# A graph network's preparation: order check and counts at the landing of the destinations, node statistics under the fetch of tiles, second round of turns inside the first pass

### What is the reference?

```python
edge_index = jnp.stack([src, dst])
h = jnp.maximum(_layernorm(x, axis=-1), 0.0)
x = x + _L0_gnn_ref(h, edge_index, edge_weight, ...)   # weighted sum of h[src] over the edges of dst
h = jnp.maximum(_layernorm(x, axis=-1), 0.0)
x = x + _L1_gnn_ref(h, src, dst, ...)                  # attention, 4 heads
h = jnp.maximum(_layernorm(x, axis=-1), 0.0)
x = x + _L2_gnn_ref(edge_index, h, ...)                # two attention passes, 4 heads and 1
h = jnp.maximum(_layernorm(x, axis=-1), 0.0)
x = x + _L3_gnn_ref(h, edge_index, node_type_8, edge_type_8, ...)   # two typed attention passes, 8 heads
```

### What does the change do?

The order check and the counting of destinations go to the front of `prepare`, ahead of and behind the building of the payload; the counts of ScalarE start when the destinations are there as floats. The statistics and the normalization of the nodes, and the two stores of tables that go with them, move into `cut_tiles`, behind the point where the tiles' places are known. GpSimd clears the sums at the start instead of VectorE later. The second round of turns and all that reads it move into `weighted_pass`, into other banks of PSUM. Only declarations and two views are left out of this diff.

```diff
--- before.py
+++ after.py
@@ -305,16 +306,14 @@
     ohf = oh[:, :, :, :].rearrange("p u t n -> p (u t n)")
     raw = [ohf[:, f * EPC:(f + 1) * EPC] for f in range(4)]
     names = ["src", "dst", "edge_type_8", "edge_weight"]
-    zeroed, consts, built, stored, checked, check_sum, nodes_in, types_in, last_zeroed = (sem(n) for n in (
+    zeroed, consts, built, stored, checked, check_sum, types_in, last_zeroed, dst_float, bounds = (sem(n) for n in (
         "pads_zeroed", "consts_made", "payload_built", "payload_stored", "order_checked",
-        "order_summed", "nodes_loaded", "types_loaded", "last_block_zeroed"))
-    var_ready, std_ready, scale_ready, normed, table_out = (sem(f"n0_{n}") for n in (
-        "variance", "deviation", "scale", "normed", "table_out"))
+        "order_summed", "types_loaded", "last_block_zeroed", "dst_as_float", "bounds_made"))
+    e.nodes_in, e.counted, e.signed = sem("nodes_loaded"), sem("counts_made"), sem("signs_summed")
     loaded = [sem(f"loaded_{n}") for n in names]
     whole = 16 * (len(EDGE_PARTS) + 1)
-    stats = e.r_at[:, 0:6 * NB].rearrange("p (b f) -> p b f", f=6)
-    mv = e.r_at[:, 160:160 + 2 * NB].rearrange("p (b f) -> p b f", f=2)
-    rstd, shift = e.r_at[:, 224:224 + NB], e.r_at[:, 0:NB]
+    cnt = small[:, 0:32]
+    signs = rflat[:, 6000:6000 + EPC]
     ntI = small[:, 160:192].bitcast(I32)
     nextI = small[:, 262:263].bitcast(I32)
     nextF = small[:, 263:264]
@@ -332,6 +331,7 @@
             pool.affine_select(out=ident[:, :], in_=ident[:, :], compare_op=ALU.not_equal, fill=1.0,
                                base=0, pattern=[[-1, P]], channel_multiplier=1).then_inc(consts, 1)
             pool.iota(iotaF[:, :].bitcast(I32), pattern=[[1, P]], base=0, channel_multiplier=0).then_inc(consts, 1)
+            pool.memset(e.acc[:, :], 0.0)
 
         @block.sync
         def _(sp):
@@ -366,20 +366,15 @@
         def _(act):
 
             x = A["x"]
-            act.dma_start(xN[:, 0:NB - 1, :], x[0:(NB - 1) * P, :].rearrange("(b p) d -> p b d", p=P)).then_inc(nodes_in, 16)
+            act.dma_start(xN[:, 0:NB - 1, :], x[0:(NB - 1) * P, :].rearrange("(b p) d -> p b d", p=P)).then_inc(e.nodes_in, 16)
             act.wait_ge(last_zeroed, 1)
-            act.dma_start(xN[0:NLAST, NB - 1, :], x[(NB - 1) * P:N, :]).then_inc(nodes_in, 16)
-            act.wait_ge(nodes_in, 32)
-            act.dma_start(e.x_d.rearrange("(b p) d -> p b d", p=P), xN[:, :, :]).then_inc(table_out, 16)
-            act.wait_ge(var_ready, 1)
-            nc.scalar.activation(rstd, rstd, ACT.Sqrt).then_inc(std_ready, 1)
-            act.wait_ge(scale_ready, 1)
-            for b in range(NB):
-                ins = nc.scalar.activation(e.hN[:, b, :], xN[:, b, :], ACT.Relu, bias=shift[:, b:b + 1], scale=rstd[:, b:b + 1])
-            ins.then_inc(normed, 1)
-            act.wait_ge(normed, 1)
-            act.dma_start(e.t0_d.rearrange("(b p) d -> p b d", p=P), e.hN[:, :, :]).then_inc(table_out, 16)
-            act.wait_ge(table_out, 32)
+            act.dma_start(xN[0:NLAST, NB - 1, :], x[(NB - 1) * P:N, :]).then_inc(e.nodes_in, 16)
+            act.wait_ge(bounds, 1)
+            act.wait_ge(dst_float, 1)
+            for n, b in enumerate(range(BY_ACT, NB)):
+                if n:
+                    act.wait_ge(e.signed, n)
+                nc.scalar.activation(signs, dstF, ACT.Sign, bias=e.r_at[:, b:b + 1], accum_out=cnt[:, b:b + 1]).then_inc(e.signed, 1)
 
         @block.vector
         def _(dve):
@@ -389,22 +384,21 @@
             V.memset(nextI, int(NO_NODE)).then_inc(zeroed, 1)
             V.memset(xN[:, NB - 1, :], 0.0).then_inc(last_zeroed, 1)
             V.memset(ntI[:, 0:32], 0).then_inc(zeroed, 1)
+            for b in range(BY_ACT, NB):
+                ins = V.memset(e.r_at[:, b:b + 1], 0.5 - b * P)
+            ins.then_inc(bounds, 1)
             c.step(dve, V.memset(tail, 0.0))
             c.step(dve, V.memset(tail.bitcast(I32)[:, :, 1], int(NO_NODE)))
             dve.wait_ge(consts, 4)
             c.step(dve, V.tensor_copy(iotaF[:, :], iotaF[:, :].bitcast(I32)))
 
-            dve.wait_ge(nodes_in, 32)
-            for b in range(NB):
-                ins = V.bn_stats(stats[:, b, :], xN[:, b, :])
-            c.step(dve, ins)
-            for b in range(NB):
-                ins = V.bn_aggr(mv[:, b, :], stats[:, b, :])
-            c.step(dve, ins)
-            V.tensor_scalar(rstd, mv[:, :, 1], 1e-5, None, ALU.add).then_inc(var_ready, 1)
-            dve.wait_ge(std_ready, 1)
-            c.step(dve, V.reciprocal(rstd, rstd))
-            V.scalar_tensor_tensor(shift, mv[:, :, 0], -1.0, rstd, ALU.mult, ALU.mult).then_inc(scale_ready, 1)
+            dve.wait_ge(loaded[1], whole + 32)
+            V.tensor_copy(dstF, raw[1].bitcast(I32)).then_inc(dst_float, 1)
+            dve.wait_ge(dst_float, 1)
+            c.step(dve, V.tensor_copy(nextF, nextI))
+            c.step(dve, V.tensor_tensor(scratch[:, 0:EPC - 1], dstF[:, 0:EPC - 1], dstF[:, 1:EPC], ALU.is_gt))
+            c.step(dve, V.tensor_reduce(bad[:, 0:1], scratch[:, 0:EPC - 1], AX, ALU.max))
+            V.tensor_tensor(bad[:, 1:2], dstF[:, EPC - 1:EPC], nextF, ALU.is_gt).then_inc(checked, 1)
 
             for f in (1, 0, 2, 3):
                 dve.wait_ge(loaded[f], whole + (32 if f == 1 else 0))
@@ -414,11 +408,9 @@
                     ins = V.tensor_copy(pay.bitcast(I32)[:, :, f], raw[f].bitcast(I32))
             ins.then_inc(built, 1)
 
-            c.step(dve, V.tensor_copy(dstF, raw[1].bitcast(I32)))
-            c.step(dve, V.tensor_copy(nextF, nextI))
-            c.step(dve, V.tensor_tensor(scratch[:, 0:EPC - 1], dstF[:, 0:EPC - 1], dstF[:, 1:EPC], ALU.is_gt))
-            c.step(dve, V.tensor_reduce(bad[:, 0:1], scratch[:, 0:EPC - 1], AX, ALU.max))
-            V.tensor_tensor(bad[:, 1:2], dstF[:, EPC - 1:EPC], nextF, ALU.is_gt).then_inc(checked, 1)
+            for b in range(1, BY_ACT):
+                c.step(dve, V.tensor_scalar(scratch, dstF, float(b * P), 0.0, ALU.is_lt, ALU.add, accum_out=cnt[:, b:b + 1]))
+            V.memset(small[:, 258:259], 0.0).then_inc(e.counted, 1)
             dve.wait_ge(check_sum, 1)
             c.step(dve, V.tensor_reduce(nextF, ps[:, 0, 0:2], AX, ALU.max))
             c.step(dve, V.tensor_scalar(flagI, nextF, 0.5, None, ALU.is_gt))
@@ -588,28 +583,18 @@
         @block.sync
         def _(sp):
             sp.wait_ge(read, 1)
-            sp.dma_start(e.seg_d.rearrange("(k p) c -> p k c", p=P), seg).then_inc(tables_out, 16)
+            sp.dma_start(e.seg_d.rearrange("(k p) c -> p k c", p=P), seg).then_inc(e.tables_out, 16)
             with nc.allow_non_contiguous_dma(reason="two numbers a tile"):
-                sp.dma_start(e.link_d[0:1, 1:1 + 2 * NTP].rearrange("a (k p n) -> p (a k) n", p=P, n=2), links).then_inc(tables_out, 16)
-                sp.dma_start(e.link_d[0:1, 0:1], seg[0:1, 0, P:P + 1]).then_inc(tables_out, 16)
-            sp.wait_ge(mask_rows_kept, 2)
-            rows = e.mask_d.rearrange("b (t n) -> (b t) n", n=P)
-            sp.dma_start(rows[0:P, :], maskR[:, 0:P]).then_inc(tables_out, 16)
-            sp.dma_start(rows[P:P + MB, :], maskR[0:MB, P:2 * P]).then_inc(tables_out, 16)
-            sp.wait_ge(tables_out, 80)
+                sp.dma_start(e.link_d[0:1, 1:1 + 2 * NTP].rearrange("a (k p n) -> p (a k) n", p=P, n=2), links).then_inc(e.tables_out, 16)
+                sp.dma_start(e.link_d[0:1, 0:1], seg[0:1, 0, P:P + 1]).then_inc(e.tables_out, 16)
+            sp.wait_ge(e.tables_out, 48)
 
         @block.vector
         def _(dve):
             c = Chain(cut)
-            for b in range(BY_ACT, NB):
-                ins = V.memset(e.r_at[:, b:b + 1], 0.5 - b * P)
-            ins.then_inc(bounds, 1)
             dve.wait_ge(numbered, 1)
             c.step(dve, V.tensor_copy(tile, tileI))
 
-            for b in range(1, BY_ACT):
-                c.step(dve, V.tensor_scalar(scratch, dstF, float(b * P), 0.0, ALU.is_lt, ALU.add, accum_out=cnt[:, b:b + 1]))
-            V.memset(small[:, 258:259], 0.0).then_inc(counted, 1)
             dve.wait_ge(totals, 1)
             V.tensor_copy(R[:, 1:BY_ACT], ps[:, 0, 1:BY_ACT])
 
@@ -640,6 +625,19 @@
             c.step(dve, V.tensor_reduce(start, upcoming, AX, ALU.add))
             c.step(dve, V.scalar_tensor_tensor(start, tile, float(P), start, ALU.mult, ALU.add))
             V.tensor_scalar(startI, start, float(E), None, ALU.min).then_inc(placed, 1)
+
+            dve.wait_ge(e.nodes_in, 32)
+            for b in range(NB):
+                ins = V.bn_stats(stats[:, b, :], e.xN[:, b, :])
+            c.step(dve, ins)
+            for b in range(NB):
+                ins = V.bn_aggr(mv[:, b, :], stats[:, b, :])
+            c.step(dve, ins)
+            V.tensor_scalar(rstd, mv[:, :, 1], 1e-5, None, ALU.add).then_inc(var_ready, 1)
+            dve.wait_ge(std_ready, 1)
+            c.step(dve, V.reciprocal(rstd, rstd))
```

(84 more changed lines are left out.)

### What did one profiled run look like?

One profiled execution on the slowest core, in us unless ns is written; L12 is line 12 of the kernel. 1 busy time (PEld: TensorE's weight loads), 2 busy tenths in 40 slices (PEclk: granted clock), 3 DMA queues, 4 the chain that ended last, 5 costly groups with the idle time before them and its releaser, 6 DMA issues. The chain is left out here.

```text
span 6851.4 us, 92813 instructions
## 1 busy us (share of the span) xinstructions
PE 4685.2 (68%) x26423; PEld 3967.3 (58%) x26423; DVE 4944.6 (72%) x14309; ACT 1666.6 (24%) x5319; POOL 4758.0 (69%) x4996
## 2 busy tenths in 40 slices
PE   2555555566666677877688788857787776676666
PEld 1444444555555466666566666646677675565655
DVE  4444443788888688888688778857777774888887
ACT  2433333122222111111133323312222221112121
POOL 3777776777777577777577777547667663777775
PEclk8676766777777788888789889967787776777777
DMA  4544444666666454545455555556667664666665
GB/s 129 171 158 162 160 159 150 209 216 211 215 210 207 128 168 156 168 156 168 135 177 189 182 164 189 170 167 223 218 223 230 211 211 129 227 219 227 219 226 157
DMA packets 407532, 1266.65 MB, mean 185 GB/s; under 512 B 128582, under 2 KB 189766, under 8 KB 320630
## 3 DMA queue, kind: packets, MB, share of 16 engines
q1 hardware_dynamic: 200000, 760.73, 30.3%
q0 software_dynamic: 199760, 495.12, 26.3%
q10 hardware_dynamic: 7270, 4.88, 0.3%
HBM read 1083.37 MB, written 176.98 MB: 184 GB/s over the span
## 5 line engine op out<-in xcount | busy, mean ns | idle before, releaser
L777 POOL DMA_INDIRECT gathered_rows<-table_l,arena x3048 | 2912.0, 955 | 1083.6 <-issue 911.5
L1188 DVE TENSOR_TENSOR acc<-acc,ps 128x136 f32 (+2 forms) x4160 | 1209.2, 291 | 517.4 <-PE ps L1328 354.3
L1280 PEld LDWEIGHTS ps<-dst_side,onehot_t 128*128 128x128 f32 x8320 | 1307.2, 235 | 445.7 <-issue 370.7
L1280 PE MATMUL ps<-dst_side,onehot_t 128*128 x8320 | 1416.8, 325 | 184.1 <-issue 106.9
L777 POOL DMA_INDIRECT gathered_rows<-table_l,src_rel_edges x1116 | 1061.3, 951 | 617.9 <-issue 330.6
L1328 PE MATMUL ps<-weighted_rows,onehot 128*128 128x136 f32 (+2 forms) x8320 | 1271.3, 314 | 14.8 <-DVE acc L1188 11.1
L1328 PEld LDWEIGHTS ps<-weighted_rows,onehot 128*128 128x128 f32 x8320 | 1215.4, 225 | 48.5 <-issue 38.4
L1109 DVE TENSOR_REDUCE scores<-products 128x16 f32<-128x512 f32 (+2 forms) x1040 | 711.5, 684 | 27.0
L900 PE MATMUL ps<-gathered_rows,onehot 128*128 128x128 f32 x1664 | 338.7, 367 | 473.3 <-ACT gathered_rows L837 471.4
L777 POOL DMA_INDIRECT arena<-table_l,src_rel_edges x544 | 517.9, 952 | 193.6 <-issue 161.8
L864 DVE TENSOR_TENSOR acc<-acc,ps 128x128 f32 x832 | 238.5, 287 | 535.8 <-PE ps L900 498.7
(11 more groups left out here) (321 smaller groups left out, 6208.1 us busy)
## 6 DMA issues: line engine op xcount, KB each, us to landing
onehot_t<-onehots_turned SPq DMA_DIRECT2D x260, 1024.0 KB
onehot<-onehots SPq DMA_DIRECT2D x260, 1024.0 KB
onehots<-onehot SPq DMA_DIRECT2D x52, 1024.0 KB, 6.6
onehots_turned<-onehot_t SPq DMA_DIRECT2D x52, 1024.0 KB, 4.3
table_l<-arena SPq DMA_DIRECT2D x50, 1024.0 KB
gathered_rows<-table_l,arena POOLq DMA_INDIRECT x3048, 2.5
segment_flags_sb<-segment_flags SPq DMA_DIRECT2D x1300, 8.2 KB
arena<-type_mask_rows SPq DMA_DIRECT2D x75, 256.0 KB
```

The lines of the kernel that those rows point to most:

```text
L777: pool.indirect_dma_start(out=home(v, t // GC)[:, t % GC, :], out_offset=None, in_=table, in_offset=bass.IndirectOffsetOnAxis(ap=index[:, ...
L1188: V.tensor_tensor(a, a, ps[:, BP + n % 3, at:at + PW], ALU.add).then_inc(e.acc_step.sem, 1)
L1280: ins = nc.tensor.matmul(ps[:, BZ + k, g * P:(g + 1) * P], e.ohT[:, u, t * P:(t + 1) * P], kRows[:, bass.ds(bs[t % 8], D)], start=not by_p ...
```

### How fast was the old version?

| | us |
|---|---|
| time, median of 3 runs (lowest, highest) | 6849.43 (6848.14, 6852.22) |
| time of the profiled execution | 6853.72 |
| its span | 6851.4 |
| busy: PE / DVE / POOL / ACT | 4685.2 / 4944.6 / 4758.0 / 1666.6 |
| the clearing of the sums (L665) | 2.89 |
| second round of turns, first LDWEIGHTS to the end of the last copy (L718 to L687) | 94.60 to 104.70 |
| first fetch of rows of the first pass issued, first rows weighed | 105.89, 114.59 |
| next fetches of rows issued at | 107.66, 108.90, 110.16, 111.40 |
| last row fetch of the first pass weighed (start of the last L837) | 1163.1 |

### Did it help?

New time over old: 0.9962, so close to no change.

The changed kernel takes 6823.75 us (median of 7 runs, 6820.63 to 6829.01) against 6851.67 us before (7 runs, 6842.28 to 6853.93). The ratio is 0.9962 with a 95% interval of 0.995 to 0.9974, that is 18 to 34 us less out of 6851.67. The profiled execution has a span of 6818.9 us, 32.5 us less than the 6851.4 us before; the medians are 27.9 us apart. TensorE's granted clock is the same in both traces (0.766 before, 0.767 after), so it is not the cause. Part of the difference between 32.5 and 27.9 is the choice of executions: the traced one of the changed kernel is the quickest of its seven, 3.1 us under their median, and that of the kernel before (6853.72 us) is 2.1 us above its median. Single executions of one kernel lie up to 12 us apart in these rounds, so the last few microseconds are not to be read from totals, but the traces can be compared landmark by landmark.

The account below looks back on a forecast made before the run. The prediction took a chain of dependent steps, up to the end of tile cutting and the first row fetch, as the bound: -22.5 + 1.5 - 10 + 0.5 = -30.5 us, giving 6819 us; 8 in 10 between 6809 and 6831.

Parts of the forecast that it names:

- The kernel is bound by a chain up to the first fetch: Preparation before the first pass: dependent steps hold back the first row fetch; what they give up moves the end equally.
- Totals of the counts at 35.3 instead of 57.87 us, -22.5: Preparation: payload built at about 19 us, counts following at once, so totals stand at about 35.3 us; -22.5 us.
- The terms, 19 + 13 + 0.4 + 2 + 1: Up to the totals: payload built at 19 us, VectorE's counts 13, flag 0.4, change of block 2, matmul 1.
- Statistics under the fetch of tiles make VectorE late by 1.5 us: From totals to fetched tiles: VectorE gains 7.7 us of statistics, loses 2.89 of clearing, had 2.73 idle; about +1.5 us.
- The second round of turns goes out of the chain, -10: Before the first pass: the second round of turns and its copies, 94.6 to 104.7 us, leave the chain; -10 us.
- The head of the first pass costs 0 to +2, in the sum +0.5: Start of the first pass: 7 us of TensorE and 3 of VectorE precede the first products; 0 to +2, counted +0.5.
- The sum of -30.5 us and 6819 us: Whole kernel: all terms together give -30.5 us and 6819 us; chance of faster 0.88.

Follow-up runs that it names:

- the six traces: One profiled execution each of the kernel before, the changed kernel, its unedited repeat, and the changed kernel with counts, statistics or turns put back; spans 6818.9 to 6851.4 us.
- the second trace of the same kernel: Nothing edited: the changed kernel run again beside the three kernels with parts put back; 6824.12 us (4 runs), ratio 0.9954 to the kernel before.

### Why was the prediction right?

The main cause of the measured 27.9 us (6851.67 to 6823.75) is that the chain of dependent steps ahead of the first pass became 33.9 us shorter: the first row fetch moved from 105.89 to 72.01 us, and in the traces all later passes moved with it, by 30.8 to 32.5 us. Two parts make it up. Counts, statistics, order check and the clearing of the sums together give 23.8 us: with only the second round of turns undone the pass still began at 82.07 instead of 105.89. The turns give the other 10.0 us. Order check and clearing were not undone alone. In the kernel before they cost the chain nothing that the trace shows: behind the check VectorE had 11.3 us to spare until its next block, and behind the clearing, 2.89 us long, it still waited 2.73 us for the fetched tiles. In the changed kernel VectorE comes to the tiles without a wait, so the clearing left there would have cost some 2.9 us (an estimate from these rows, not run).

- *The kernel is bound by a chain up to the first fetch, and what it gives up arrives at the end.* Right, within several us. With the counts, the statistics with the normalization, or the second round of turns put back alone, the first pass began 6.8, 11.5 and 10.0 us later than in the changed kernel, and the medians were 6834.72, 6840.01 and 6832.58 us instead of 6824.12: 10.6, 15.9 and 8.5 us more. From the start of the second pass to the end, the six traces took 5665.8 to 5668.7 us, whatever was ahead. Why the medians differ from the moves of the first fetch by 4 to 6 us in three of the four cases (the whole change: 33.9 and 27.9) is not shown; executions of one kernel lie up to 17 us apart.
- *Totals of the counts at 35.3 instead of 57.87 us, -22.5.* The mechanism is right and the size was too small by 2.4 us: 32.99, which is -24.88. (The terms, 19 + 13 + 0.4 + 2 + 1, add to 35.4.) VectorE's counts began at 17.5 us and not at 19, they took 12.5 us and not 13, and the change of block 1.6 us and not 2. ScalarE's counts were done at 25.5 us, ahead of VectorE's at 30.0, as predicted.
- *Why this part is worth so much* was only half told in the prediction, which named the nodes' landing and the end of a block. Before, that block was held by the store of the normalized nodes: VectorE was done at 32.3 us, the store was issued by 35.6 and needed 7.1 us, and the next block began at 43.41. With statistics and normalization put back into the changed kernel the same thing returned: VectorE done at 39.8, next block at 45.09, pass 11.5 us later. With the counts put back alone the pass began only 6.8 us later, though VectorE spends over 12 us on them, because the loading block lasts until its own store has landed at 23 us in any case. The two single costs at the first fetch, 6.8 and 11.5, add to 18.3 and not to the 23.8 of both together. So, worked out and not run, either move alone, with order check and clearing moved as well, would have brought 12.3 us (counts: 23.8 less the 11.5 that the statistics' move still adds) or 17.0 us (statistics: 23.8 less 6.8), and the two overlap by 5.5. This is read from the preparation, which repeats within 0.2 us. The medians do not show it: there the single costs are 10.6 and 15.9 us, together 26.5, and both moves are worth 20.8 (6853.4 less 6824.12 is 29.3, less 8.5 for the turns).
- *Statistics under the fetch of tiles make VectorE late by 1.5 us.* The direction is right, and the size was met partly by luck. VectorE came to the tiles 23.52 us earlier where the totals had come 24.88 earlier, so 1.36 us late. But the prediction's own terms, 7.7 us of statistics less 2.89 of clearing and 2.73 of waiting, give 2.1 and not 1.5. In the trace the statistics took 7.87 us, which leaves 2.24, and VectorE's other steps between the tiles' places and the tiles took 0.88 us less than before (6.23 instead of 7.11), which nobody had predicted. TensorE's first round of turns then took 4.96 us instead of 5.63 in this trace; the idle time of VectorE in front of its end was 5.01 us here and 5.48 in the second trace of the same kernel, so most of that gain did not return.
- *The second round of turns goes out of the chain, -10.* Right in size: from the first copies of the first round to the first fetch it is 3.84 us instead of 13.43, so -9.6, and 10.0 when the turns were put back. About half a microsecond was lost to a new end of the block: VectorE's last copy there ended at 70.26 us, but a small store of tile links, out by 65.7, took 5.2 us to land, until 70.9, and the next block began at 71.3. In the second trace of the changed kernel the copy ended at 70.63 and the pass began at 72.05, no later than this to speak of: the store set the end there too.
- *The head of the first pass costs 0 to +2, in the sum +0.5.* Not to be told from chance. From its first fetch to that of the second pass, the pass took 1081.1 and 1082.0 us in the changed kernel, 1079.7 before, 1080.2 with the turns put back, and, with the turns in the pass, 1078.6 with the counts and 1080.4 with the statistics put back. The first rows were weighed 6.8 to 7.8 us after the first fetch in the four traces with the turns in the pass, and 8.5 and 8.7 us after it in the two without: the turns did not delay them.
- *The sum of -30.5 us and 6819 us.* The measured median of 6823.75 us is 4.8 us above it and inside the range of 6809 to 6831; 2.2 of these 4.8 are in the start, as 6819 is counted from 6849.43 us and the kernel before took 6851.67 in the rounds of the comparison. The forecast of -30.5 was 2.6 us too much against the medians (-27.9) and 2.0 too little against the traces (-32.5); the interval is 18 to 34 us less. The first fetch moved by 33.9 us, 2.9 more than the terms ahead of it gave (31.0). The terms of the chain can be judged to 1 us, the total only to several, and that it came out this near is partly luck.

The Trainium skill ("DMA: Bandwidth & Descriptors", section "Rules for kernel authors") advises to issue a transfer early, compute, and wait for it late. The traces agree: the node table's store, 7.2 us from issue to landing, is now issued at 58.04 us and has landed before its block ends at 71 us, while before the other engines waited for it.

### What carries over to other kernels?

Ask of every block's end which engine or store comes last, and how long the others have been done: work that stands behind the end and depends on nothing in flight belongs into that gap. Two moves around one barrier need not add, so price them together: here 12.3 and 17.0 us alone (worked out, not run) would make 29.3, and both brought 23.8 at the first fetch. In front of a phase whose fetches follow one another at a fixed rate (here one per 1.25 us), what the first fetch gained was at the end of the trace within some 3 us, and the turns that now run beside the first fetches (5.8 us of TensorE) were hidden while the first rows were on their way.

### What was not expected of the hardware?

GpSimd's clearing of the sums, moved to the start, held up VectorE, as far as the rows show. These rows are the changed kernel's timeline; the same cast took 0.23 us at the same point before:

```profile
1.83 2.92 POOL L334 MEMSET acc<- 128x3400 f32 x1
1.99 2.85 DVE L393 CAST iota_row<-iota_row 128x128 f32<-128x128 int32 x1 [0.20 <-POOL iota_row L333]
```

The cast ends at 4.84, right after the clearing at 4.75, and it took 2.85 us in all five traces with this clearing. The Trainium skill ("SBUF — State Buffer", section "SBUF: two separate sides") says that GpSimd and a VectorE instruction in a mode that uses two ports share a pair of ports, which the one that starts first holds for its whole instruction while the other waits; the trace agrees with that, though it does not show the mode of the cast. Here it costs nothing, as VectorE then waits for the destinations until 10.48 us.

A load of 12 KB of node types takes SyncE's queue 10 us to issue (9.4 to 10.4 us in the six traces), and the payload's store stands behind it in the same queue:

```profile
7.07 10.02 SPq L357 DMA_DIRECT2D small<-in_node_type  x1
...
17.73 0.35 SPq L360 DMA_DIRECT2D edges_sorted<-gathered_rows  x1
```

Before, the payload was ready only at 28.35 us and this could not matter. Now the load ends at 17.1 us and the payload at 17.7, so 0.6 us is all the room that is left. That a faster payload would wait for this load follows from the order in the queue and was not run.
